# Attention with a convolved score map: maxima taken and placed per query half, and query taps spread over the head groups

## The chip, the cores and the metric

One NeuronCore of a Trainium2 chip runs the whole kernel. The metric is the device time of one execution in microseconds, median of several. The notation: TensorE is PE (PEld its weight loads), VectorE is DVE, ScalarE is ACT, GpSimd is POOL, SyncE is SP; "q" behind a name is the queue on which an engine issues transfers.

## The reference

Input x has 2 sequences of 1024 tokens with 256 features. After a layer norm, `q`, `k` and `v` are made for 16 heads of 16 features. The score map of each head, with everything above the diagonal set to 0, is convolved with a 3x3 kernel of that head (a softmax over nine numbers made from a context), masked causally and put through a softmax:

```python
attn = einsum('bhqd,bhkd->bhqk', q, k) * scale
attn0 = where(mask, 0.0, attn)
attn = conv(attn0, kernels[b, h])          # 3x3, zero padded, one kernel per sequence and head
attn = where(mask, -inf, attn)
p = softmax(attn, axis=-1)
out = einsum('bhqk,bhkd->bhqd', p, v)
```

A projection with a residual follows, and a feed-forward part that routes each token to experts, twice.

## The kernel before

The program has three blocks with a barrier between them. `block1` makes `qT`, `kT` (features on partitions), `vaug` (v with a column of ones), the tap weights `kerP`, and writes the keys of unit 0 to DRAM and loads them. `block2` (L631) is attention and holds the whole change. `block3` is projection, routing and experts; it reads attention's output from DRAM.

Attention works on 4 units `u` of 8 heads and, inside, on 8 groups `g` of 4 heads (two groups a unit). The convolution is moved to the query side. For each half unit `n = 2u + half` (512 queries) `taps` (L1047) on VectorE makes three shifted combinations of the query by nine operations, each `1 x 512` per partition: three scalings (L1062) and six multiply-adds (L1068). ScalarE rounds them (`round_q`, L883) to `qhi`, VectorE takes what is left, `qlo` (`low_parts`, L1074). SyncE writes both parts to DRAM and reads them back with other partitions as `Q1` (high part, 8 slots of 1024 queries) and `Q2` (low part), with `K` the shifted keys in two parts. `Q1` has one more row, `MROW`, for the negated maximum of each query.

The two keys nearest to the diagonal, where the mask cuts the 3x3 window, have scores of their own. GpSimd's `prepare` (L832) makes their products `dprod`, ten operations per half unit, after rounding the unit's keys (`khi`, `klo`); the ring item `diag` sums them over features on TensorE, 32 matmuls of 8 columns each (L952), and VectorE copies them to `d01`.

A softmax needs a maximum first. For each group 48 `max` items (`CHUNKS`: 4 heads, 8 query tiles, key chunks of 512) are one matmul each (L960), with 128 to 512 columns, whose row maximum VectorE takes (L1095 where the mask bears on it, L1099 elsewhere). `finish_max` (L1123) folds them with the diagonal scores and negates; `turn_m` transposes them (L965), VectorE copies them to `mrow` (L1104), and ScalarE's queue issues one transfer (`place_max`, L911) into `MROW`. `own_exps` and GpSimd's `own_terms` (L857) make the diagonal's own part of the output.

The main loop of a group has 12 slots, in this order of (query half, key tile): half 0 with key tiles 0 to 3, then half 1 with key tiles 4 to 7 and 0 to 3. In a slot TensorE makes scores for 4 heads (L994 with 97 rows, L995, and a mask matmul L999), in slots 0 to 3 with 512, 384, 256 and 128 columns, and then weighs v with the exponentials of the slot before (L1014); ScalarE makes the exponentials (L898), two heads at a time.

Between the scores TensorE takes ring items, which go through 3 PSUM banks (`RB`; 7 in the prologue) in one fixed order that `stage_ring` (L696) writes out for TensorE and VectorE alike. For group `g` it holds the 48 `max` items of group `g + 1`, six a slot in slots 2 to 9, `turn_m` in slot 10, the transposed outputs (`out`, slots 3 and 7), and `diag` of the next unit in slot 1 of odd groups. In the prologue (`g = -1`) all 48 items of group 0 come before the first score. The taps of the next unit stand in VectorE's order in the even groups 0, 2 and 4: half 0 in slots 0 to 2, half 1 in slots 6 to 8, three operations a slot, low parts in slots 5 and 11. SyncE's order is written out in `load_kq1`, `load_q2`, `load_vprev`, `write_high`, `write_low` and `write_ao`.

## Time and profile before

| | us |
|---|---|
| median of 3 runs | 1100.94 (1093.5, 1100.94, 1101.89) |
| the profiled execution | 1094.08 |
| its span, first to last instruction | 1092.3 |
| attention: first scores to last output | 183.7 to 606 |
| prologue of attention: first tap to first score | 120.7 to 183.7 |
| mean granted clock of TensorE | 0.856 |

A view of stretches gives for each engine the microseconds in which it was busy and, in brackets, how many instructions; PEclk is the granted clock, 1.00 for 2.4 GHz and 0.50 for 1.2 GHz. In a timeline a row is its start, its length, the engine, the line, the operation, output<-inputs with shapes and a count; in square brackets stands how long the engine sat idle before and who ended it.

### The profile page before, as it was taken

Reading aid. Unit: us, or ns where it says so; the run is one execution under the profiler, and the core shown is the slowest. Engines: PE = TensorE matmul, PEld = TensorE weight load, DVE = VectorE, ACT = ScalarE, POOL = GpSimd, SP = SyncE. Lnnn points to the kernel's source line nnn. Section 1 sums busy time; section 2 is a strip of 40 time slices with the busy share of each in tenths; the row PEclk is TensorE's granted clock in tenths of the full one; section 3 lists DMA queues with packets and bytes.
Section 4 is the critical chain, followed back from the end, with each engine's and each line's share of the span. In section 5 each row is a group of like instructions: output and inputs, shape, how many; then the busy total and the mean of one; then the engine's idle time right before and its main releaser. Section 6 shows DMA issues by size and latency. Waiting matters only on the chain. (4 is left out here: it accounts for less than half of the span.)

```text
span 1092.3 us, 17124 instructions
## 1 busy us (share of the span) xinstructions
PE 899.4 (82%) x5320; PEld 661.0 (61%) x5320; DVE 639.5 (59%) x1690; ACT 421.2 (39%) x739; POOL 410.4 (38%) x421
## 2 busy tenths in 40 slices
PE   4768347999999999999999503598999999999992
PEld 2456135556555565556555303488888888888892
DVE  6951576593848485948460294664746466475434
ACT  0423101333432443343446323245446446544441
POOL 6111373442061405240110260335465454647541
PEclk8777755678967898889999855699999999999997
DMA  7061162037253715471610662122134114414524
GB/s 270 17 175 36 63 181 70 29 115 195 54 150 130 201 51 146 145 201 52 175 49 11 225 252 77 35 88 98 54 122 141 59 69 141 140 55 142 172 69 135
DMA packets 84798, 125.36 MB, mean 115 GB/s; under 512 B 26468, under 2 KB 56935, under 8 KB 84583
## 3 DMA queue, kind: packets, MB, share of 16 engines
q1 hardware_dynamic: 75494, 99.96, 30.4%
q0 software_dynamic: 8832, 24.13, 6.5%
q8 instruction: 52, 0.85, 0.3%
q14 instruction: 36, 0.29, 0.1%
q10 hardware_dynamic: 384, 0.13, 0.0%
HBM read 82.62 MB, written 41.44 MB: 114 GB/s over the span
## 5 line engine op out<-in xcount | busy, mean ns | idle before, releaser
L898 ACT ACTIVATE Pt<-spair 128x1024 f32<-128x1024 f32 (+1 forms) x192 | 155.0, 812 | 250.7 <-PE spair L999 194.6
L960 PE MATMUL ring<-K,Q 96*128 96x512 f32 (+2 forms) x356 | 152.4, 459 | 42.1 <-DMA Q<-q_parts_scratch 35.9
L1095 DVE CUSTOM_DVE_ANT_0 ring<-ring,max_mask 128x512 f32<-128x512 f32 (+3 forms) x268 | 135.1, 526 | 76.0 <-PE ring L960 75.0
L994 PE MATMUL spair<-Q,K 97*128 97x512 f32 (+3 forms) x384 | 158.0, 411 | 4.9 <-DMA Q<-mrow 2.6
L995 PE MATMUL spair<-Q,K 96*128 96x512 f32 (+3 forms) x384 | 144.5, 376 | 0.0
L1612 POOL DMA_INDIRECT y_tokens<-yo,y_row x92 | 97.5, 1060 | 118.4 <-ACT yo L1816 106.5
L960 PEld LDWEIGHTS ring<-K,Q 96*128 96x128 f32 x356 | 76.3, 228 | 90.4 <-DVE mx L1095 35.9
L1604 POOL DMA_INDIRECT xd<-x_tokens,x_row x92 | 101.7, 1106 | 69.0 <-DVE x_row L2065 42.1
L2181 DVE TENSOR_TENSOR xTlo<-xb,xThi 128x256 fp32r<-128x256 f32 x92 | 39.0, 424 | 150.1 <-ACT xThi L1847 149.6
L994 PEld LDWEIGHTS spair<-Q,K 97*128 97x128 f32 x384 | 83.1, 216 | 31.6 <-ACT Pt L898 14.8
L1835 ACT ACTIVATE h<-hb 128x512 f32<-128x512 f32 x92 | 55.0, 598 | 106.7 <-PE hb L1720 106.7
L1014 PE MATMUL pv<-Pt,vaug 128*32 128x512 f32 (+3 forms) x768 | 92.2, 556 | 0.9
L995 PEld LDWEIGHTS spair<-Q,K 96*128 96x128 f32 x384 | 82.3, 214 | 5.3
L864 POOL TENSOR_TENSOR esum<-e 128x32 f32<-128x32 f32 x8 | 2.0, 252 | 206.2 <-ACT e L909 206.0
L1720 PE MATMUL hb<-w1hi,xThi 128*128 x184 | 61.4, 415 | 21.2 <-DVE xTlo L2181 18.5
L1099 DVE TENSOR_REDUCE mx<-ring 128x1 f32<-128x512 f32 x88 | 60.5, 688 | 24.2 <-PE ring L960 23.6
L999 PE MATMUL spair<-mask_k,identb 128*128 128x130 bf16 (+2 forms) x288 | 70.8, 246 | 0.0
L1742 PE MATMUL yb<-w2hi,hThi 128*128 x368 | 67.1, 304 | 1.8 <-ACT yo L1816 0.9
L2176 DVE TENSOR_TENSOR hTlo<-tb,hThi 128x512 fp32r<-128x512 f32 x92 | 63.6, 691 | 8.3 <-ACT hThi L1841 3.6
L1816 ACT COPY yo<-yb 128x256 f32<-128x256 f32 x92 | 34.4, 374 | 80.3 <-PE yb L1742 79.7
L1742 PE MATMUL yb<-w2lo,hThi 128*128 x368 | 59.0, 283 | 0.0
L1720 PE MATMUL hb<-w1hi,xTlo 128*128 x184 | 58.9, 402 | 0.0
(325 smaller groups left out, 1724.5 us busy)
## 6 DMA issues: line engine op xcount, KB each, us to landing
K<-k_parts_scratch SPq DMA_DIRECT2D x64, 192.0 KB, 4.5
Q<-q_parts_scratch SPq DMA_DIRECT2D x64, 192.0 KB, 5.3
Q<-q_parts_scratch SPq DMA_DIRECT2D x128, 96.0 KB, 2.7
yg<-y_tokens SPq DMA_DIRECT2D x32, 256.0 KB
q_parts_scratch<-qhi SPq DMA_DIRECT2D x8, 768.0 KB, 3.7
q_parts_scratch<-qlo SPq DMA_DIRECT2D x8, 768.0 KB, 4.1
w1lo<-in_w1T SPq DMA_DIRECT2D x8, 512.0 KB, 9.0
w2lo<-in_w2T SPq DMA_DIRECT2D x8, 512.0 KB, 9.7
```

The source lines that it names most:

```text
L898: nc.scalar.activation(Pt[:, n % 2, 2 * pair:2 * pair + 2, off:QB], spair[pair][:, :, off:QB], ACT.Exp).then_inc(p_ready, 1)
L960: last = nc.tensor.matmul(bank[:, 0:hi - lo], Q1[0:MROW, slot, qt * P:(qt + 1) * P], K[0:MROW, slot, lo:hi], start=True, stop=True)
L994: nc.tensor.matmul(bank[:, o:QB], K[:, slot, keys], Q1[:, slot, q0:q1], start=True, stop=False)
L995: last = nc.tensor.matmul(bank[:, o:QB], K[0:MROW, slot, keys], Q2[:, qb, h, o:QB], start=False, stop=not masked)
L999: last = nc.tensor.matmul(bank[:, a:b_], identb[:], mask_k[:, ma - kt * P:mb - kt * P], start=False, stop=True)
L1014: last = nc.tensor.matmul(pv[32 * h:32 * h + 32, off:QB], vaug[:, c0:c0 + 32], Pt[:, n % 2, h, off:QB], start=(kt == FIRST_KT[qb]), stop=( ...
L1095: nc.vector.tensor_tensor_reduce(bank[:, 0:width], bank[:, 0:width], max_mask[:, QB - diag:QB - diag + width], 1.0, -BIG, ALU.add, ALU.max ...
L1604: pool.indirect_dma_start(xd[:, n % XB, :], None, xs_d[ph % B], at, bounds_check=T - 1).then_inc(xd_in[n % XB], 16)
L1612: pool.indirect_dma_start(ys_d[ph % B], at, yo[:, n % SL, :], None, bounds_check=2 * T + NTILE * P - 1).then_inc(y_out[n % SL], 16)
L1720: last = nc.tensor.matmul(hb[n % 2][:], xT[a][:, n % 2, c * P:(c + 1) * P], w1[b_][:, c, bass.ds(at, F)], start=(m == 0), stop=(m == 3 * D ...
L1742: last = nc.tensor.matmul(yb[:], hT[a][:, n % 2, f * P:(f + 1) * P], w2[b_][:, f, bass.ds(at, D)], start=(m == 0), stop=(m == 3 * FC - 1))
L2176: eng.tensor_tensor(hT[1][:, n % 2, :], tb[n % 2][:], hT[0][:, n % 2, :].bitcast(F32), ALU.subtract).then_inc(hlo_done, 1)
```

## The change

- The maxima of a group are two lists: `LOW`, 16 items of the lower 512 queries, and `HIGH`, 32 of the upper ones. Each half has its fold, its `nm`, its transposition (`turn`), its `mrow`, its semaphore, and a placing of four transfers, one for each head.
- In the prologue stand the 16 low items, the diagonal of half 0, the low `turn`, and 12 of the high items of group 0. Its other 20 high items stand in slots 0 to 2 of group 0, the diagonal of half 1 in slot 1, and the high fold in slot 3.
- In a later group the slots 3 to 6 hold the low items of the next group, slots 7 to 11 hold 26 of its high items, and the other 6 stand in slots 0 and 1 of its own turn, with the high fold and `turn` in slot 2. `out(g, 0)` moves from slot 7 to 8. The scores of slot 0 wait for the low row alone, those of slot 4 for the high one.
- `diag` is two items per unit, 16 matmuls each, in slots 3 and 4 of odd groups.
- Of the taps, group 0 keeps two halves; groups 1 to 4 take one each, over slots 0 to 6, with rounding in slot 7 and low parts in slot 10.
- GpSimd's `prepare` is called per half unit and never starts before both first tap halves are done; `own_terms(g)` stands in group `g` itself. Half 1's tap buffers in the prologue are no more in `Pt` but in `own`, `vprev`, `oT` and `ao`, for which the load of `vprev` and the first output copy get waits.
- SyncE loads the lower half of `Q1` for group 0 right after the first write has landed, and the upper half after the second; its order is rewritten.

```diff
...
-CHUNKS = [(h, qt, c) for h in range(GH) for qt in range(TB) for c in range((qt * P) // QB + 1)]
+HQ = QB // P
+LOW = [(h, qt, 0) for h in range(GH) for qt in range(HQ)]
+HIGH = [(h, qt, c) for h in range(GH) for qt in range(HQ, TB) for c in range(2)]
+SPLIT = {0: 12}
+LOW_AT, HIGH_AT = (4, 4, 4, 4), (6, 5, 5, 5, 5)
+FINISH_LOW = 8
+TAP_HALVES = {0: (2, 3), 1: (4,), 2: (5,), 3: (6,), 4: (7,)}
+TAP_STEPS = {0: (0, 1), 1: (2, 3), 2: (4,), 3: (5,), 4: (6,), 5: (7,), 6: (8,)}
...
+def finish_high_at(g):
+    return 3 if g == 0 else 2
+def split_of(g):
+    return SPLIT.get(g, sum(HIGH_AT))
...
+        nm = sb("nm", [P, 2, GH, HQ])
+        mrow = [sb(f"mrow{half}", [GH * HQ, P]) for half in range(2)]
...
-        vprev = sb("vprev", [P, TB, GH, HD])
-        own = sb("own", [P, 2, TB, GH, HD])
+        own3 = sb("own3", [P, 3, QB])
+        own = own3[:, 0:2, :].rearrange("p w (t h d) -> p w t h d", t=TB, h=GH)
+        vprev = own3[:, 2, :].rearrange("p (t h d) -> p t h d", t=TB, h=GH)
...
+            return own3[:], oT[:, 0, :], oT[:, 1, :], ao[:].rearrange("p w k h d -> p (w k h d)")
...
+            if g < 0:
+                low = [("max", 0, c) for c in LOW]
+                out += [(0, it) for it in low[:-HQ] + [("diag", 0, 0)] + low[-HQ:]]
+                out += [(1, ("turn", 0, 0))]
+                out += [(1, ("max", 0, c)) for c in HIGH[:split_of(0)]]
+                return out
+            left = HIGH[split_of(g):]
+            first = finish_high_at(g)
+            per = -(-len(left) // first)
+            out += [(n // per, ("max", g, c)) for n, c in enumerate(left)]
+            if g == 0:
+                out.append((1, ("diag", 0, 1)))
             if g >= 1:
                 out.append((3, ("out", g - 1, 1)))
+            if nxt < NG:
+                if nxt % 2 == 0:
+                    out += [(3 + half, ("diag", nxt // 2, half)) for half in range(2)]
+                out += spread(3, LOW_AT, [("max", nxt, c) for c in LOW])
+                out.append((FINISH_LOW + 1, ("turn", nxt, 0)))
+            out.append((FINISH_LOW, ("out", g, 0)))
+            if nxt < NG:
+                out += spread(3 + len(LOW_AT), HIGH_AT, [("max", nxt, c) for c in HIGH[:sum(HIGH_AT)]])
+            out.append((first, ("turn", g, 1)))
...
+                u, r = g // 2, HD * (GH * (g % 2) + h)
+                for part in range(2):
+                    sp.dma_start(Q1[part * KROWS:(part + 1) * KROWS, GH * (g % 2) + h, cols].bitcast(F32),
+                                 qs_d[0, u, r:r + HD, :, cols]).then_inc(done, 16)
...
-                sp.wait_ge(qlo_out, 32 * (u + 1))
+                sp.wait_ge(qlo_out, 16 * (2 * u + qb + 1))
...
                 if g >= 1:
                     sp.wait_ge(own_ready, 3 * g)
+                else:
+                    sp.wait_ge(dprod_ready, 4)
+                    sp.wait_ge(qlo_ready, 2)
...
             write_high(0)
+            sp.wait_ge(qhi_out, 16)
+            for h in range(GH):
+                load_q1(0, h, slice(0, QB), q1_low_in)
+            write_high(1)
             write_low(0)
-            write_high(1)
-            load_kq1(0)
+            sp.wait_ge(qhi_out, 32)
+            for h in range(GH):
+                load_q1(0, h, slice(QB, T), kq1_in[h])
+            load_q2(0, 0)
             write_low(1)
+            load_vprev(0)
+            load_q2(0, 1)
             load_kq1(1)
-            load_q2(0, 0)
-            load_q2(0, 1)
-            load_vprev(0)
             for g in range(NG):
+                halves = TAP_HALVES.get(g, ())
                 if g + 1 < NG and g >= 1:
                     load_kq1(g + 1)
                 if g >= 1:
                     write_ao(g - 1, 1)
-                if g + 1 < NG:
-                    load_vprev(g + 1)
-                more = g % 2 == 0 and g // 2 + 1 < NU
-                if more:
-                    write_high(g + 2)
-                    write_low(g + 2)
+                if g == 0:
+                    write_high(halves[0])
+                    write_low(halves[0])
                 if g + 1 < NG:
                     load_q2(g + 1, 0)
+                    load_vprev(g + 1)
+                if halves:
+                    write_high(halves[-1]) if g else None
                 write_ao(g, 0)
-                if more:
-                    write_high(g + 3)
-                    write_low(g + 3)
+                if halves:
+                    None if g else write_high(halves[-1])
+                    write_low(halves[-1])
                 if g + 1 < NG:
                     load_q2(g + 1, 1)
...
+            def round_keys(u):
+                if u > 1:
+                    pool.wait_ge(k_out, 32 * (u - 1))
+                nc.gpsimd.tensor_copy(khi[:], kT[:, u, :]).then_inc(khilo_ready, 1)
+                pool.wait_ge(khilo_ready, 2 * u - 1)
+                nc.gpsimd.tensor_tensor(klo[:], kT[:, u, :], khi[:].bitcast(F32),
+                                        ALU.subtract).then_inc(khilo_ready, 1)
...
+            def prepare(n):
...
+                u, half = divmod(n, 2)
                 if u:
...
+                    pool.wait_ge(ring_full, ring_index[("diag", u - 1, half)] + 1)
+                t0 = half * QB
+                pool.wait_ge(taps_done, max(n + 1, 2))
+                q_, a1, a2, b2 = tap_buffers(n)
...
+                    pool.wait_ge(dprod_ready, 2 * n + kind + 1)
...
                 nc.gpsimd.tensor_tensor(own[:, w], own[:, w], vprev[:], ALU.add).then_inc(own_ready, 1)
             prepare(0)
-            own_terms(0)
+            prepare(1)
             for g in range(NG):
-                if g % 2 == 0 and g // 2 + 1 < NU:
-                    prepare(g // 2 + 1)
-                if g + 1 < NG:
-                    own_terms(g + 1)
+                halves = TAP_HALVES.get(g, ())
+                if halves and halves[0] % 2 == 0:
+                    round_keys(halves[0] // 2)
+                own_terms(g)
+                for n in halves:
+                    prepare(n)
         @block.scalar
...
+                if g == 0:
+                    act.wait_ge(dprod_ready, 4)
...
-            def place_max(g):
...
+            def place_max(g, half):
...
-                act.dma_start(Q1[MROW:MROW + 1, s0:s0 + GH, :].bitcast(F32), mrow[:]).then_inc(mrow_in, 16)
+                for h in range(GH):
+                    act.dma_start(Q1[MROW:MROW + 1, s0 + h, half * QB:(half + 1) * QB].bitcast(F32),
+                                  mrow[half][h * HQ:(h + 1) * HQ, :]).then_inc(mrow_in[half], 16)
             round_q(0)
             round_q(1)
-            place_max(0)
-            own_exps(0)
+            place_max(0, 0)
             for g in range(NG):
                 for i in range(NI):
...
                         turn_out(g, 0)
-                    if g % 2 == 0 and g // 2 + 1 < NU and i in (HALF_SLOTS - 2, 2 * HALF_SLOTS - 2):
-                        round_q(2 * (g // 2 + 1) + i // HALF_SLOTS)
-                if g + 1 < NG:
-                    place_max(g + 1)
-                    own_exps(g + 1)
+                    if i == finish_high_at(g):
+                        place_max(g, 1)
+                        own_exps(g)
+                    if i == FINISH_LOW + 1 and g + 1 < NG:
+                        place_max(g + 1, 0)
+                    if g == 0 and i in (4, 10):
+                        round_q(TAP_HALVES[0][i // 6])
+                    if g and g in TAP_HALVES and i == 7:
+                        round_q(TAP_HALVES[g][0])
...
+                    _, u, half = it
+                    pe.wait_ge(dprod_ready, 2 * (2 * u + half + 1))
                     for kind in range(2):
-                        for k in range(TB):
-                            col = (kind * TB + k) * UH
-                            last = nc.tensor.matmul(bank[:, col:col + UH], dprod[:, kind, k * P:(k + 1) * P],
+                        for k in range(HQ):
+                            col = (kind * HQ + k) * UH
+                            t0 = (half * HQ + k) * P
+                            last = nc.tensor.matmul(bank[:, col:col + UH], dprod[:, kind, t0:t0 + P],
...
-                    if (qt, c) == (0, 0):
+                    if g == 0 and (h, qt, c) == LOW[0]:
+                        pe.wait_ge(q1_low_in, 16 * 2 * GH)
+                    elif (qt, c) == ((HQ, 0) if g == 0 else (0, 0)):
                         pe.wait_ge(kq1_in[slot], 64 * (g // 2) + 32)
...
+                elif it[0] == "turn":
+                    _, g, half = it
+                    pe.wait_ge(nm_ready, 2 * g + half + 1)
+                    last = nc.tensor.transpose(bank[0:GH * HQ, 0:P], nm[:, half].rearrange("p h t -> p (h t)"), ident[:])
...
-                if i == 0:
-                    pe.wait_ge(mrow_in, 16 * (g + 1))
                 if kt == FIRST_KT[qb]:
+                    pe.wait_ge(mrow_in[qb], 16 * GH * (g + 1))
                     pe.wait_ge(q2_in[qb], 128 * (g + 1))
...
+                    items = [it for it in stage_items(g, i) if it[0] != "turn" or it[2] == 0]
...
+                    _, u, half = it
+                    ins = nc.vector.tensor_copy(d01[:, :, half * HQ:(half + 1) * HQ, :],
+                                                bank[:, 0:2 * HQ * UH].rearrange("p (c t h) -> p c t h", c=2, t=HQ))
...
+                    if half == 0:
+                        s.mark(nc.vector.tensor_scalar(d01[:, 1, 0, :], d01[:, 1, 0, :], first_neg[:, 0:1], None, ALU.add))
...
+                        dve.wait_ge(mrow_in[half], 16 * GH * g)
+                    nc.vector.tensor_copy(mrow[half][:], bank[0:GH * HQ, 0:P]).then_inc(ring_free, 1)
...
+            def finish_max(g, half):
                 hh = GH * (g % 2)
+                cols = slice(half * HQ, (half + 1) * HQ)
                 dv = [d01[:, k, :, hh:hh + GH] for k in range(2)]
-                last = max(ring_index[("max", g, CHUNKS[-1])], ring_index[("diag", g // 2)])
+                last = max(ring_index[("max", g, (HIGH if half else LOW)[-1])], ring_index[("diag", g // 2, half)])
                 dve.wait_ge(ring_free, last + 1)
...
+                m = mx[:, :, cols]
+                if half:
+                    s.link(nc.vector.tensor_tensor(m, m, mx[:, :, TB:TB + HQ], ALU.max))
                 for k in range(2):
-                    s.link(nc.vector.tensor_tensor(mx[:, :, 0:TB], mx[:, :, 0:TB],
-                                                   dv[k].rearrange("p t h -> p h t"), ALU.max))
+                    s.link(nc.vector.tensor_tensor(m, m, dv[k][:, cols].rearrange("p t h -> p h t"), ALU.max))
...
+                    dve.wait_ge(ring_full, ring_index[("turn", g - 1, half)] + 1)
+                nc.vector.tensor_scalar(nm[:, half].bitcast(F32R), m, -1.0, None, ALU.mult).then_inc(nm_ready, 1)
+            def own_scores(g):
+                hh = GH * (g % 2)
+                dve.wait_ge(nm_ready, 2 * g + 2)
...
-                    ins = nc.vector.tensor_tensor(e01[:, g % 2, k], dv[k], nm[:].rearrange("p h t -> p t h"), ALU.add)
-                    s.mark(ins) if k == 0 else ins.then_inc(dless_ready, 1)
+                    for half in range(2):
+                        cols = slice(half * HQ, (half + 1) * HQ)
+                        ins = nc.vector.tensor_tensor(e01[:, g % 2, k, cols], d01[:, k, cols, hh:hh + GH],
+                                                      nm[:, half].rearrange("p h t -> p t h"), ALU.add)
+                        s.mark(ins) if k + half < 2 else ins.then_inc(dless_ready, 1)
...
             taps(0, range(9))
-            taps(1, range(3))
+            taps(1, range(9))
             low_parts(0)
-            taps(1, range(3, 9))
-            low_parts(1)
             for it in stage_items(-1, 0):
                 ring_give(it)
-            finish_max(0)
-            for it in stage_items(-1, NI):
+            finish_max(0, 0)
+            ring_give(("turn", 0, 0))
+            low_parts(1)
+            for it in stage_items(-1, 1)[1:]:
                 ring_give(it)
             for g in range(NG):
-                more = g % 2 == 0 and g // 2 + 1 < NU
-                n0 = 2 * (g // 2 + 1)
+                halves = TAP_HALVES.get(g, ())
                 for i in range(NI):
                     items = stage_items(g, i)
-                    half, third = divmod(i, HALF_SLOTS)
-                    if i == LAST_MAX + 1 and g + 1 < NG:
-                        finish_max(g + 1)
-                    for m in range(max(len(items), 3)):
+                    if i == finish_high_at(g):
+                        finish_max(g, 1)
+                        own_scores(g)
+                    if i == FINISH_LOW and g + 1 < NG:
+                        finish_max(g + 1, 0)
+                    if g == 0:
+                        n, steps = halves[i // 6], range(3 * (i % 6), 3 * (i % 6) + 3) if i % 6 < 3 else ()
+                    else:
+                        n, steps = (halves[0], TAP_STEPS.get(i, ())) if halves else (0, ())
+                    for m in range(max(len(items), len(steps))):
                         for it in items[m:m + 1]:
                             ring_give(it)
-                        if more and half < 2 and third < 3 and m < 3:
-                            taps(n0 + half, [3 * third + m])
-                    if more and half < 2 and third == HALF_SLOTS - 1:
-                        low_parts(n0 + half)
+                        for step in steps[m:m + 1]:
+                            taps(n, [step])
+                    if g == 0 and i in (5, 11):
+                        low_parts(halves[i // 6])
+                    if g and halves and i == 10:
+                        low_parts(halves[0])
             for it in stage_items(NG, 0):
                 ring_give(it)
```

## Rows read from the trace of the kernel before

**Rows 1.** The page: busy us (share of the span) and instructions

```profile
PE 899.4 (82%) x5320; PEld 661.0 (61%) x5320; DVE 639.5 (59%) x1690; ACT 421.2 (39%) x739; POOL 410.4 (38%) x421
```

**Rows 2.** The chain that ended last, in time: start us, us, what

```profile
610.62 5.12 DMA xn<-attn_scratch
```

**Rows 3.** Stretches: length us; PE, PEld, DVE, ACT, POOL busy (instructions); PEclk, DMA share, GB/s

```profile
126.20:150.70 24.50, 0.00 (x0) 0.00 (x0) 17.78 (x11) 2.94 (x2) 23.55 (x15) 0.50 0.37 125
150.70:183.70 33.00, 26.69 (x82) 20.45 (x82) 27.98 (x98) 0.26 (x1) 7.13 (x7) 0.50 0.62 155
183.70:248.00 64.30, 61.41 (x282) 36.26 (x282) 44.20 (x111) 22.85 (x28) 32.28 (x25) 0.69 0.23 75
248.00:300.30 52.30, 52.09 (x317) 32.40 (x317) 32.92 (x107) 20.49 (x27) 5.47 (x7) 0.90 0.46 119
300.30:364.70 64.40, 58.86 (x285) 35.13 (x285) 43.79 (x113) 23.23 (x29) 31.45 (x25) 0.76 0.46 135
364.70:415.80 51.10, 50.61 (x317) 31.92 (x317) 32.90 (x107) 20.48 (x27) 5.29 (x7) 0.93 0.46 120
415.80:473.60 57.80, 52.76 (x285) 31.68 (x285) 42.74 (x113) 23.02 (x29) 31.18 (x25) 0.85 0.51 149
473.60:523.00 49.40, 48.47 (x301) 31.71 (x301) 29.63 (x101) 19.30 (x25) 4.45 (x5) 0.93 0.46 120
523.00:571.00 48.00, 46.49 (x303) 27.06 (x302) 29.09 (x99) 21.56 (x30) 4.63 (x6) 1.00 0.45 116
571.00:606.00 35.00, 34.24 (x236) 19.10 (x236) 2.36 (x8) 20.50 (x27) 2.50 (x3) 1.00 0.09 24
```

**Rows 4.** Timeline 120 to 143 us, VectorE and GpSimd

```profile
120.69 0.48 DVE L1062 TENSOR_SCALAR qf<-qT,kerP 128x512 f32<-128x512 f32 x1 [17.53 <-issue]
...
126.11 3.12 DVE L1062 TENSOR_SCALAR Pt<-qT,kerP 128x512 f32<-128x512 f32 x3
...
126.28 1.27 POOL L850 TENSOR_TENSOR dprod<-qf,kT 128x512 f32<-128x512 f32 x1 [20.54 <-DVE qf L1068]
...
131.89 9.75 DVE L1068 SCALAR_TENSOR_TENSOR Pt<-qT,kerP,Pt 128x512 f32<-128x512 f32 x6
```

**Rows 5.** Timeline 127 to 197 us: transfers, first maximum, diagonal, slots 0 and 3

```profile
127.73 0.58 SPq L740 DMA_DIRECT2D q_parts_scratch<-qhi  x1
...
146.82 3.61 SPq L766 DMA_DIRECT2D Q<-q_parts_scratch  x8
...
150.74 1.11 PE L960 MATMUL ring<-K,Q 96*128 96x128 f32 x3 [32.14 <-DMA Q<-q_parts_scratch]
...
168.77 4.42 PE L952 MATMUL ring<-sumsel,dprod 128*128 128x8 f32 x20
...
183.70 0.80 PE L994 MATMUL spair<-Q,K 97*128 97x512 f32 x1 [2.55 <-DMA Q<-mrow]
...
196.89 0.27 PE L994 MATMUL spair<-Q,K 97*128 97x128 f32 x1
```

**Rows 6.** The page: issues of one line, count, KB each, us to landing

```profile
q_parts_scratch<-qhi SPq DMA_DIRECT2D x8, 768.0 KB, 3.7
```

**Rows 7.** Maxima (L960, L1095, L1099) in the prologue and in group 1

```profile
150.70:183.70 33.00, 19.84 (x48) 13.49 (x48) 0.50 0.62 155
...
248.00:300.30 52.30, 19.31 (x72) 0.90 0.46 119
...
248.00:300.30 52.30, 8.26 (x12) 0.90 0.46 119
```

**Rows 8.** The row's placing (mrow): issue on ScalarE's queue, ns, and landing

```profile
L915 ACTq DMA_DIRECT2D Q<-mrow x8: 510/522/610, 181.5 to 568.7; - x8
...
DMA to landing us min/median/max: 2.1/2.2/3.0
```

**Rows 9.** A stretch of 4 us in group 1, columns as in rows 3

```profile
252.00:256.00 4.00, 4.00 (x30) 3.61 (x29) 0.52 (x2) 0.38 (x2) 0.63 (x1) 0.82 0.86 234
```

**Rows 10.** Timeline: the first maximum in group 2

```profile
308.21 0.30 PE L960 MATMUL ring<-K,Q 96*128 96x128 f32 x1 [1.48 <-DMA Q<-q_parts_scratch]
```

89 lines of the change are left out of this document (23 added, 66 removed).

## The prediction

> **What bounds the kernel now.** I read the page's busy shares first [rows 1], then the chain that ended last [rows 2], then the stretches by stage [rows 3], and only then single instructions. TensorE is busy 82% of the span, more than any other engine. The chain's first long piece starts at 610.6 us, when the output of attention is read back: block 3 has a chain of its own behind attention and nothing of it is changed, so a microsecond taken from attention should come off the end. The reader is to see three things in [rows 3]. First, 24.5 us in which TensorE does nothing and 33.0 us in which it runs at clock 0.50, before the first score. Second, group 6 (523 to 571 us), with 48 maxima matmuls and no taps, takes 48.0 us at clock 1.00; group 7, with no maxima, 35.0 us. Third, groups 0, 2 and 4, which also carry two tap halves each, take 64.3, 64.4 and 57.8 us at 0.69, 0.76 and 0.85; groups 1, 3 and 5 take 52.3, 51.1 and 49.4 us. Attention lasts 371 us if every group had the pace of group 6 (7 x 48 + 35); it lasts 422. The 51 us between are time at half clock and waits for VectorE, which is busy 43 to 44 us in the groups with taps and 29 to 33 us elsewhere.
>
> **The start of attention.** Now: taps of half 0 end at 126.1 us, 5.4 us after their start. Then GpSimd begins its products, and the same nine operations of half 1 take 3.1 + 9.75 = 12.9 us on VectorE, 2.4 times as long [rows 4]. The Q1 loads start at 146.8 us, behind the write of half 1, the first maximum at 150.7 [rows 5].
> After the change GpSimd's first wait is for both halves, so taps of half 1 run alone: 126.1 + 5.4 = 131.5 us. The write of half 0 is issued at 127.7 and its landing takes 3.7 us [rows 6], so the eight half-width Q1 loads go from 131.4, eight by 0.45 us (3.61 for 8) to 135.0; they land some 3.9 us after issue, the time from 146.82 to 150.74. All eight are waited for, so the first low maximum starts near 138.5 us, 12 us earlier. In front of it VectorE has only the low part of half 0 (2.8 us, to 134.3), which is hidden.
> Twelve low maxima follow. A maximum costs VectorE (19.31 + 8.26)/48 = 0.57 us on average [rows 7]; the low ones are narrower, 0.45 (my estimate from that mean): to 144.5. Then the diagonal half: it needs ten operations of GpSimd, whose fifteen between 126.2 and 150.7 us took 23.55 us while VectorE was busy [rows 3], 1.57 each, 15.7 for ten; with less beside them I take 15: 131.5 + 15 = 146.5. Its 16 matmuls cost 4.42/20 = 0.22 us each at half clock [rows 5]: 150.0. Four low maxima 1.8, the fold and the negation 0.7, transposition and copy 0.7: 153.2. Four row transfers on ScalarE's queue, 0.52 each to issue and 2.2 to land [rows 8], give 157.5. Beside them VectorE rounds the low part of half 1 (2.4) and reduces twelve high maxima (12 x 0.57 = 6.8): 162.4; TensorE is three ring banks ahead, 161. So group 0 starts at 161 us instead of 183.7: **22.7 us earlier**. SyncE's queue carries a new wait here: the load of vprev waits for all products of GpSimd (131.5 + 2 x 15 = 161.5), and the upper half of Q2 and group 1's Q1 stand behind it, 16 issues by 0.45 us, landed near 173. TensorE needs them in slots 4 and 3, near 183; 10 us of cover, and if GpSimd were that much slower each microsecond would show.
>
> **Group 0.** It takes the work over. Slots 0 to 2 lasted from 183.7 to 196.9 with six maxima [rows 5]. They now have 20 (14 more; at half clock TensorE spends 19.84/48 = 0.41 us on one [rows 7]: 5.7) and half a diagonal (16 x 0.22 = 3.5): 22.4 us. VectorE needs 20 x 0.57 + 5.4 for taps = 17 us beside it, hidden. Slots 3 to 11 have the same 42 maxima and one tap half as now, 51.1 us. New is the upper row: the fold stands in slot 3 and slot 4 reads the row, so TensorE waits 0.3 + 4 x 0.52 + 2.2 = 4.6 us with only the weighing beside it; I take 4. Group 0 ends at 161 + 22.4 + 51.1 + 4 = 238.5 instead of 248.0: **9.5 us left of the 22.7**. Bounds: -22.7 if clock and length are as now, 0 if the clock stays at a half.
>
> **Groups 1 to 4: the taps.** The six tap halves were in three groups, three steps in each of six slots, where VectorE had six maxima (3.4 us) besides: 5.4 us of work in a slot that TensorE does in 4.0 (48.0/12). Now each of groups 1 to 4 carries one half, one or two steps a slot, in slots with two to four maxima: 2.5 to 3.5 us. Two peaks stay: slot 8 with five maxima, the fold and an output (some 5.5), and slot 10 with the low part (1.75 + 2.9), 2 us over the pace together, some of it taken up by three ring banks. I charge 2.5 us per half. The diagonals of groups 1, 3 and 5 cost 4.3, 3.1 and 1.4 us over group 6 now; they become two pieces of 16 matmuls in slots 3 and 4, and I charge 0.5 us each. Group 1: 51.0; 2: 50.5; 3: 51.0; 4: 50.5: 203.0 against 225.6 now, **22.6 us less**. Bounds: a tap half costs now (64.3 - 48)/2 = 8.2 to (57.8 - 48)/2 = 4.9 us; at 4.9 each, with the diagonals as now, groups 1 to 4 take 192 + 19.6 + 7.4 = 219; at 6.5 each 225, no gain. At nothing, 192.
> The clock is the larger part of this. In group 1 it was 0.82 on average from 252 to 256 us, on its way to a half, although the profile has TensorE busy in all 4.00 us of the stretch [rows 9]; what ran there were the diagonal's 32 matmuls of eight columns. In the groups with taps it fell where VectorE was late.
> The Trainium skill (TensorE: Matmul & The Clock Gate, section The HAM clock gate) has the clock depend on how busy the engine has been. Read by busy time alone, the fall in group 1 would not have come, and with fuller slots 0 and 1 groups 1 to 4 would stay at full clock, 192 us and a total near 1055; the row speaks against so plain a reading.
>
> **Groups 5 to 7 and small edits.** Six high maxima of each group go into slots 0 and 1 of its own turn. At 13.0/48 = 0.27 us each at full clock they add 1.6 us to group 7 (35.0 to 36.6) and change the others by nothing. Group 5 gains 0.5, half of a diagonal's cost. Two rows of four transfers each take the place of one transfer; ScalarE's queue issues for 2.1 us at a time, with the exponentials of the next slot behind it and TensorE's scores two slots on behind those. The upper row lands before slot 4 only if TensorE's slot 3 (scores, four maxima, weighing, four transpositions; some 4.5 us) is as long as issue, landing and the four small operations of own scores ahead of the copy (2.1 + 2.2 + 0.7 = 5.0). I charge 0.5 us for each of seven groups: 3.5; the end is rival (c). That the row at a group's start comes two slots earlier gains nothing, since the weighing of the last slot stands there too. The wait for loads in slot 2 (1.48 us in group 2 [rows 10], some less in two later groups) goes, since low maxima start in slot 3; group 6's pace holds such a wait already, so I credit 1.9 in all. GpSimd's own terms move into their own group, four operations, hidden up to the output in slot 8. Sum: 1.6 - 0.5 + 3.5 - 1.9 = 2.7, **3 us more**.
>
> **Sum.** -9.5 - 22.6 + 3 = -29.1. The profiled execution took 1094.1 us (1092.3 span and 1.8 around it): 1065. The three runs have 1093.5, 1100.9 and 1101.9, so the profiled one lies 6.9 us under the median; I add half of it, 3.4: **1068 us**.
>
> **Rivals.** (a) *The clock holds.* The spread taps and the split diagonal leave groups 1 to 4 at the pace of group 6, and group 0 returns to full clock early and lasts 67 us. For it: group 6 has it with 29 us of VectorE work. Against: 41 us in the new groups. -20 - 33 + 1: 1042 in the profile, 1045.
> (b) *A tap half costs what it cost.* Each of four groups loses the clock once, as groups 1 and 3 do without taps now. Against it: those groups recover within 9 us. At 5.7 a half, with the diagonals as now, they take 192 + 22.8 + 7.4 = 222.2, 3.4 less: -9.5 - 3.4 + 3, 1084 in the profile, 1088.
> (c) *Slower: the upper row.* In each group TensorE waits at slot 4 for the upper maxima row. Price: 5 us of stall and then a stretch at half clock as in group 1 (255 to 264 us, 4.5 us lost), 9.5 in seven groups less the 0.5 charged: +63; total 1065 + 63 = 1128. It decides once the loss passes 4.2 us a group beyond what I charge (29.1/7). Against it: slot 3 covers most of the 5 us, and group 6 kept clock 1.00 through its short waits.
> (d) *The start does not move*, because vprev's wait holds the upper Q2 back or the first loads are slow; group 0 then ends at 183.7 + 22.4 + 51.1 + 4 = 261, 13 late: +13 - 22.6 + 3, 1087 in the profile, 1091.
>
> **How the numbers follow.** Forecast 0.45, own range 1056 to 1080; (a) 0.25; (b) 0.15; (c) 0.08; (d) 0.07. The range from 1044 to 1092 leaves out (c), part of (d) and the lower tail of (a). About 1%, 11 us, is what a measurement can tell from no change: faster by more, 0.45 + 0.25 + half of (b) and a little of (d), 0.80; within it 0.12; slower 0.08.
>
> **What would show it.** First low maximum near 138.5 us, group 0's first score near 161 and its end near 238; the second tap half 5.4 us long; groups 1 to 4 of 50 to 51 us, clock 0.9 or more; VectorE near 41 us in each; a short wait of TensorE for the maxima row in slot 4, 4 us in group 0. Wrong if group 0 lasts over 85 us, if groups 1 to 4 are over 55, or if the row's wait is over 3 us in each group.

## Result and the profile after

The changed kernel takes 1125.07 us (1124.2 to 1133.23, four runs) against 1100.54 (1093.5 to 1101.89, four): ratio 1.0253, 95% interval 1.0188 to 1.0317. The profiled execution has a span of 1123.1 us at a mean granted clock of 0.840. A ratio leaves out runs more than 1.5% above the fastest of the same kernel; a median has all of them. The forecast was 1068, faster; rival (c), the upper row, had 1128.

The start of attention in the trace after (start us, us, engine, line, operation, count, idle time before and what ended it):

```profile
131.41 1.11 PE L1018 MATMUL ring<-K,Q 96*128 96x128 f32 x3 [18.04 <-DMA Q<-q_parts_scratch]
...
140.64 3.55 PE L1008 MATMUL spair<-sumsel,dprod 128*128 128x8 f32 x16 [5.35 <-POOL dprod L900]
...
157.47 0.63 PE L1051 MATMUL spair<-Q,K 97*128 97x512 f32 x1
```

The reader is to see the low maxima at 131.4 us and the first score at 157.5, where the kernel before had 150.7 and 183.7 [rows 3, 5]. The lead is there. Then the head groups, one stretch each, with the columns of [rows 3]:

```profile
157.47:233.85 76.38, 69.59 (x313) 41.87 (x313) 51.66 (x148) 23.05 (x28) 30.95 (x26) 0.68 0.29 91
233.85:294.52 60.67, 56.70 (x322) 35.58 (x318) 42.70 (x119) 21.93 (x28) 19.60 (x15) 0.83 0.46 127
294.52:352.74 58.22, 50.58 (x290) 29.98 (x286) 38.80 (x115) 21.81 (x28) 19.20 (x16) 0.85 0.50 135
352.74:414.30 61.56, 55.52 (x322) 35.01 (x318) 39.71 (x118) 21.88 (x28) 15.81 (x14) 0.83 0.42 114
414.30:471.31 57.01, 51.13 (x290) 30.43 (x287) 38.99 (x115) 21.93 (x28) 15.80 (x14) 0.85 0.50 138
471.31:529.06 57.75, 56.08 (x322) 35.50 (x318) 32.77 (x108) 20.56 (x27) 3.54 (x4) 0.82 0.38 98
529.06:583.12 54.06, 49.91 (x290) 29.78 (x286) 31.77 (x105) 20.45 (x27) 3.54 (x4) 0.87 0.38 98
583.12:632.50 49.38, 46.25 (x251) 26.17 (x247) 7.78 (x26) 20.76 (x28) 3.55 (x4) 0.76 0.06 16
```

Group 0 ends at 233.9 instead of 248.0, 14 us ahead. Groups 1 to 7 take 398.7 us, in [rows 3] 358. (Groups here run from first score to first score; [rows 3] cut group 6 at 523, its first score is at 525.45, so by this measure group 5 was 50.9 and group 6 45.6 us.) Of these 41 us TensorE is idle for 18 and busy for 23 more. Time not at full clock, as length x (1 - PEclk) / 0.5, is 135 us in groups 1 to 7; in the kernel before, worked out in the same way, 73. Even group 7, with no taps and no maxima of a next group, takes 49.4 instead of 35. Behind attention, where nothing was changed, the profiled execution took 490.6 us against 485.5 (486.0 to 491.7 in the experiments), so some 5 of its 31 us more are not the change's.

The longest waits in the trace after name the place (us in total, times, longest):

```profile
PEld spair L1051 <- issue: 44.6, 27, 5.1
PE spair L1051 <- issue: 22.6, 7, 4.8
ACT e L959 <- issue: 17.2, 5, 4.3
```

L1051 is the score matmul that reads the maxima row. Around slot 4 of group 2:

```profile
302.44 0.59 SPq L134 DMA_DIRECT2D K<-k_parts_scratch  x1
...
303.89 0.28 DVE L1164 COPY mrow<-ring 16x128 f32<-16x128 f32 x1 [1.20 <-PE ring L1023]
...
304.20 2.60 ACTq L966 DMA_DIRECT2D Q<-mrow  x4
...
307.84 1.05 SPq L786 DMA_DIRECT2D Q<-q_parts_scratch  x2
...
312.88 0.77 PE L1051 MATMUL spair<-Q,K 97*128 97x512 f32 x1 [4.80 <-issue]
```

The four transfers of the upper row are issued by 306.8, and TensorE goes on at 312.9, 6.1 us later. In [rows 8] a row landed in 2.2 us, at DMA shares of 0.03 to 0.68 in those stretches and ahead of the next group's K and Q1 loads; here the sixteen K and Q1 loads of the next group, 192 KB each, are under way and the DMA share is 1.01. In group 7, where nothing is loaded, the same four are issued by 595.2 and TensorE resumes at 596.75. The trace's semaphore records settle what is waited for: in all eight groups the last record of the row's four transfers stands 0.1 us before TensorE goes on, and the upper half of `Q2`, the other load that slot 4 waits for, had landed 8.7 to 14.4 us earlier in groups 1 to 7. Behind the wait stands half clock. The stretches of group 7:

```profile
588.00:592.00 4.00, 4.00 (x34) 2.18 (x32) 2.38 (x11) 2.45 (x4) 0.00 (x0) 1.00 0.01 2
592.00:596.00 4.00, 2.55 (x29) 1.83 (x25) 1.46 (x5) 0.81 (x4) 0.39 (x2) 1.00 0.12 28
596.00:600.00 4.00, 3.25 (x9) 1.72 (x10) 0.00 (x0) 0.87 (x2) 3.15 (x3) 0.52 0.03 7
...
616.00:620.00 4.00, 4.00 (x19) 2.71 (x18) 1.19 (x4) 1.16 (x2) 0.00 (x0) 0.50 0.12 27
620.00:624.00 4.00, 4.00 (x27) 2.19 (x20) 0.00 (x0) 2.86 (x3) 0.00 (x0) 0.99 0.03 6
```

A wait of 2.2 us, then 24 us at 0.50 with TensorE busy almost throughout: the clock costs several times what the wait does. In two groups the wait is not the first cause. In groups 1 and 5 the clock fell at 248.0 and 483.5 us, 3.3 and 2.1 us after the first diagonal half had begun and before the wait, which ran from 249.2 to 251.0 and from 486.8 to 488.0. Group 1:

```profile
244.00:248.00 4.00, 4.00 (x41) 3.53 (x40) 3.78 (x13) 0.91 (x3) 0.90 (x2) 1.00 1.03 241
248.00:252.00 4.00, 2.14 (x8) 1.00 (x4) 1.37 (x6) 0.00 (x0) 2.64 (x3) 0.50 1.04 238
```

### The profile page after: what moved, and what is told of

It reads as the page before. It is cut to its first block and busy times, and to the rows that moved or that the text cites. A ratio compares the mean times of both kernels' runs of the same rounds, so it can differ in the third digit from the quotient of the medians.

```text
span 1123.1 us, 17298 instructions
## 1 busy us (share of the span) xinstructions
PE 915.8 (82%) x5328; PEld 670.0 (60%) x5328; DVE 644.3 (57%) x1742; ACT 421.9 (38%) x739; POOL 403.6 (36%) x421
## 5 line engine op out<-in xcount | busy, mean ns | idle before, releaser
L1018 PE MATMUL ring<-K,Q 96*128 96x256 f32 (+3 forms) x377 | 170.1, 469 | 32.9 <-DMA Q<-q_parts_scratch 20.6
L1155 DVE CUSTOM_DVE_ANT_0 ring<-ring,max_mask 128x512 f32<-128x512 f32 (+3 forms) x281 | 142.5, 526 | 90.2 <-PE ring L1018 88.0
L1051 PE MATMUL spair<-Q,K 97*128 97x512 f32 (+3 forms) x384 | 166.0, 432 | 24.8 <-issue 22.6
L1052 PE MATMUL spair<-Q,K 96*128 96x512 f32 (+3 forms) x384 | 152.6, 397 | 0.0
L1018 PEld LDWEIGHTS ring<-K,Q 96*128 96x128 f32 x377 | 87.0, 237 | 73.7 <-DVE mx L1155 30.1
L1051 PEld LDWEIGHTS spair<-Q,K 97*128 97x128 f32 x384 | 87.0, 227 | 66.8 <-issue 44.6
L1052 PEld LDWEIGHTS spair<-Q,K 96*128 96x128 f32 x384 | 87.3, 227 | 6.0
L1159 DVE TENSOR_REDUCE mx<-ring 128x1 f32<-128x512 f32 x96 | 66.1, 688 | 30.3 <-PE ring L1018 30.0
L1056 PE MATMUL spair<-mask_k,identb 128*128 128x130 bf16 (+2 forms) x288 | 74.2, 257 | 0.0
L1056 PEld LDWEIGHTS spair<-mask_k,identb 128*128 128x128 bf16 x288 | 32.5, 113 | 54.1 <-issue 50.7
```

The lines of the kernel that those rows point to most:

```text
L1018: last = nc.tensor.matmul(bank[:, 0:hi - lo], Q1[0:MROW, slot, qt * P:(qt + 1) * P], K[0:MROW, slot, lo:hi], start=True, stop=True)
L1051: nc.tensor.matmul(bank[:, o:QB], K[:, slot, keys], Q1[:, slot, q0:q1], start=True, stop=False)
L1052: last = nc.tensor.matmul(bank[:, o:QB], K[0:MROW, slot, keys], Q2[:, qb, h, o:QB], start=False, stop=not masked)
L1056: last = nc.tensor.matmul(bank[:, a:b_], identb[:], mask_k[:, ma - kt * P:mb - kt * P], start=False, stop=True)
L1155: nc.vector.tensor_tensor_reduce(bank[:, 0:width], bank[:, 0:width], max_mask[:, QB - diag:QB - diag + width], 1.0, -BIG, ALU.add, ALU.max ...
L1159: nc.vector.tensor_reduce(mx[:, h, col:col + 1], bank[:, 0:width], X, ALU.max).then_inc(ring_free, 1)
```

## Experiments

Each kernel ran 4 times or more (e12 10, e16 and e17 12 times). Each group time is from one execution, the profiled one. Each ratio is against the kernel before on the same chip; e1 to e4 shared a chip, as did e5 to e8, e9 and e10, e11 and e12, e13 to e15, e16 and e17. Across these sets the ratios are compared, not the times (1% is 11 us).

| kernel | us | ratio (95%) |
|---|---|---|
| changed | 1125.1 | 1.025 (1.019 to 1.032) |
| e1 upper row early | 1111.6 | 1.015 (1.006 to 1.024) |
| e2 e1, tap halves together | 1126.0 | 1.027 (1.020 to 1.034) |
| e3 changed, wait filled | 1120.0 | 1.017 (1.005 to 1.029) |
| e4 e1, all high of group 0 first | 1109.6 | 1.015 (1.006 to 1.024) |
| e5 e1, fold and output apart | 1108.5 | 1.012 (1.003 to 1.021) |
| e6 e1, diagonal in slots 1 and 2 | 1110.5 | 1.019 (1.008 to 1.030) |
| e7 maxima even, low first | 1137.2 | 1.041 (1.033 to 1.050) |
| e8 e7, tap halves together | 1153.3 | 1.054 (1.046 to 1.062) |
| e9 maxima head after head | 1125.2 | none given |
| e10 e9, tap halves together | 1121.6 | 1.021 (1.009 to 1.034) |
| e11 e1, diagonal in slots 6 and 10 | 1112.5 | 1.019 (1.007 to 1.032) |
| e12 e11 and e5 | 1106.2 | 1.011 (1.005 to 1.017) |
| e13 e12, diagonal left out | 1079.5 | 0.990 (0.981 to 0.998) |
| e14 e12, diagonal whole | 1105.2 | 1.015 (1.005 to 1.025) |
| e15 e12, diagonal in quarters | 1109.5 | 1.019 (1.011 to 1.028) |
| e16 e12, low from slot 4 | 1098.2 | 1.009 (1.005 to 1.014) |
| e17 e16, all high of group 0 first | 1094.4 | 1.010 (1.006 to 1.015) |

### The upper row: e1, e3, e4

e1 takes all 32 high maxima of the next group in slots 7 to 11 and folds and places the upper row in slot 0 of its own group, four slots ahead of its reader.

```
-LOW_AT, HIGH_AT = (4, 4, 4, 4), (6, 5, 5, 5, 5)
+LOW_AT, HIGH_AT = (4, 4, 4, 4), (6, 7, 7, 6, 6)
...
-    return 3 if g == 0 else 2
+    return 3 if g == 0 else 0
...
```

> From the changed kernel: all 32 high maxima of a group stand in the group before it (slots 7 to 11), and the high fold, transposition and row placing stand in slot 0 of the group's own turn instead of slot 2 (group 0 unchanged). Theory A (TensorE's wait for the upper row at slot 4 and the half clock behind it make the change slower): the wait of 2 to 5 us at slot 4 is gone in groups 1 to 7, slots 4 to 11 fall from 38 to 43 us to 31 to 35, the groups with taps last 48 to 53 us, the whole some 50 to 60 us less than the changed kernel's 1125, near 1070. Theory B (taps and small pieces in every group keep VectorE late and the clock low): the wait goes but slots 4 to 11 stay near 40 us, the whole within 20 us of 1125.

The wait at slot 4 is gone in groups 1 to 7. Slots 0 to 3 of groups 2 to 6 fall from 16 to 18.4 us to 12 to 14.2, and group 6 is now a group at full clock:

```profile
239.58:311.77 72.19, 66.99 (x322) 41.90 (x318) 42.61 (x120) 21.93 (x28) 15.68 (x14) 0.72 0.38 109
...
473.61:531.44 57.83, 56.06 (x323) 35.15 (x319) 32.29 (x109) 20.57 (x27) 3.55 (x4) 0.85 0.37 97
531.44:578.00 46.56, 44.77 (x290) 26.60 (x286) 31.21 (x106) 20.46 (x27) 3.56 (x4) 1.00 0.46 114
578.00:614.00 36.00, 34.37 (x241) 19.10 (x237) 4.07 (x19) 20.60 (x28) 3.56 (x4) 1.00 0.07 20
```

Groups 5 to 7 take 140 us instead of 161; but group 1 takes 72 instead of 61, and groups 1 to 4 gain only 3.5 us together. The ratio falls by 0.010, and the total lies within theory B's 20 us of the changed kernel, far from A's 1070. The row's wait is real and is not all.

e3 leaves the changed kernel as it is and puts 20 matmuls of 512 columns, read by nobody, at the end of slot 3 of groups 1 to 7.

```
...
+            if g:
+                out.append((3, ("fill", g)))
...
```

> The changed kernel with 20 matmuls of 512 columns added at the end of slot 3 of groups 1 to 7 (their result is not used; some 4.3 us at full clock), so TensorE works where it waited for the upper row. Theory A with the clock as the larger part of the price: slots 4 to 11 fall from 38 to 43 us to 32 to 36 with the clock near 1.00, and the whole gets 15 to 40 us shorter although work is added. If the wait itself is the price: slots 4 to 11 as in the changed kernel, the whole 0 to 15 us longer. Theory B: as the latter.

20 matmuls more in each of seven groups and the kernel is not slower: 1.017 against 1.025, intervals overlapping. Its trace shows that the clock pays for them. Groups 5 and 7:

```profile
473.25:528.50 55.25, 54.82 (x342) 36.14 (x339) 32.81 (x109) 20.47 (x27) 3.55 (x4) 0.94 0.39 103
...
584.92:626.20 41.28, 40.36 (x271) 24.23 (x267) 7.95 (x27) 20.62 (x28) 3.57 (x4) 1.00 0.07 19
```

Group 7 has 4.8 us of matmuls more and takes 41.3 us instead of 49.4, all at full clock. The wait is gone in groups 1, 3, 5 and 7 and 0.5 to 1.5 us long in the others; groups 1 to 7 take 382.9 us instead of 398.7, and the time not at full clock falls from 135 to 54 us. So TensorE's idleness in the wait costs the clock behind it, not the late row as such. What is left of the first theory's 15 to 40 us is 5 by the medians, as group 0, where nothing was filled, took 4.9 us more in this execution and the first score came 4.6 later.

e4 is e1 with all high maxima of group 0 ahead of its first score (`SPLIT = {0: 32}`).

> As e1_high_early, and all 32 high maxima of group 0 stand in the prologue, its high fold in slot 2. Moves work between prologue and group 0 alone. Group 0 starts 11 us later than in e1_high_early; if the wait at its slot 4 (4 us) and its half clock are the price of the early start it lasts 15 to 20 us less, the whole 4 to 9 us faster than e1_high_early; if work is only moved, equal within 3 us.

The first score comes at 168.5 instead of 157.4, group 0 lasts 69.5 instead of 82.2 and ends at 238.0 instead of 239.6. The total is e1's: work only changed its side of the first score.

### The taps: e2, e8

e2 is e1 with the two tap halves of a pair in groups 0, 2 and 4 again, three steps in each of six slots; e8 is the same edit on e7.

```
-TAP_HALVES = {0: (2, 3), 1: (4,), 2: (5,), 3: (6,), 4: (7,)}
+TAP_HALVES = {0: (2, 3), 2: (4, 5), 4: (6, 7)}
```

> As e1_high_early, but the tap halves stand again two in each of groups 0, 2 and 4, three steps in each of slots 0 to 2 and 6 to 8, as before the change. Theory A: spreading helps as forecast, so this is 10 to 20 us slower than e1_high_early, groups 2 and 4 at 58 to 64 us, 1 and 3 at 48 to 50. Theory B: faster than e1_high_early by 5 us or more.

> e7_even with the two tap halves of a pair of groups together in groups 0, 2 and 4, three steps in each of six slots, as in the kernel before. Theory: six maxima and three steps are 5.4 us of VectorE in a slot that TensorE does in 4.0, so groups 2 and 4 take 60 and more while groups 1 and 3 take 49 to 51: 12 to 18 us over e7_even. Rival 'a tap half costs the same wherever it is': within 5 us of e7_even.

14.4 and 16.1 us more. Spreading the taps helps, as forecast, in both orders. The groups are not as forecast: those without taps, 1 and 3, take 61.7 and 62.6 us in e2 and 66.6 and 61.1 in e8, where 48 to 51 were expected, so the gain is shown and the way it comes about is not.

### Places inside a group: e5, e6, e7, e9, e10

In groups 2 to 4 of e1 the clock still fell behind slot 8, where VectorE has the low fold, the output and seven high maxima while GpSimd makes its products:

```profile
396.56 1.16 DVE L1195 TENSOR_TENSOR mx<-mx,d 128x16 f32<-128x16 f32 x2
397.75 0.96 DVE L1198 TENSOR_SCALAR nm<-mx 128x16 fp32r<-128x16 f32 x1
398.62 0.16 DVE L1175 TENSOR_TENSOR rl<-ring,esum 128x16 f32<-128x16 f32 x1
```

e5 puts the fold one slot ahead of the output (`FINISH_LOW = 7`, output left in slot 8).

> The kernel of e1_high_early, with the fold of the low maxima of the next group one slot earlier (7) and their transposition in slot 8, while the output of slot 8 stays; e1 had both in slot 8. e1 ran 1111.6 us, and its TensorE fell to clock 0.50 for 8 to 12 us behind slot 8 in groups 1 to 5. Theory 'two things in one slot': VectorE is late only because the fold (2.1 us in three small operations beside GpSimd) and the output (1.3 us) stand in front of the same slot's maxima. Apart, the falls behind slot 8 go in most groups, 4 us each: 1090 to 1098 us. Rival 'the whole second half is too full' (26 to 32 wide maxima in slots 7 to 11, whatever their order): the fall only moves by a slot, within 5 us of e1: 1107 to 1117.

Group 2 takes 48.9 us (54.6 in e1), but groups 3, 4 and 5 take 60 to 64, and the ratio stays (1.012 against 1.015, within the intervals): one fall went, others came (this profile, 1119.8 us, is the slowest of four). e6 moves the two diagonal halves to slots 1 and 2.

> The kernel of e1_high_early, with the two diagonal halves of groups 1, 3 and 5 in slots 1 and 2 instead of 3 and 4. In e1's group 1 TensorE computed 16 matmuls of the diagonal at 249.8 us, then waited 2.5 us for a load, and ran at clock 0.50 from 255 to 288 us; that group took 72.2 us, the later ones 52 to 58. Theory 'diagonal and load wait together lose the clock': apart, group 1 takes 58 to 62 us, groups 3 and 5 lose 1 to 3 each: 1093 to 1101 us. Rival 'each alone is enough': group 1 stays at 68 or more, total 1107 to 1115.

Group 1 takes 59.6 us as the first theory wanted, and group 3, where the two halves stand at 356.5 and 361.2 us and no wait beside them, takes 68.2 instead of 54.9: half clock from 365 to 400, TensorE busy 4.00 of each 4.00 us but at the end. The total stays. e7 spreads the maxima six a slot over slots 2 to 9.

```
...
+LOW_AT, HIGH_AT = (6, 6, 4), (2, 6, 6, 6, 6, 6)
+FINISH_LOW = 6
...
```

> The steady groups with the maxima as evenly as in the kernel before: all 48 of the next group in slots 2 to 9, six a slot, the low ones first, the low fold in slot 6, the output in slot 7, the diagonal halves in slots 1 and 2, the high fold in slot 0 of the group itself; the prologue, group 0's own order and the spread taps are those of the changed kernel. Theory: the whole loss of the changed kernel against its forecast lies in the order inside the groups (the row of slot 4 and the crowded slots 7 to 11), not in the split of maxima or in the spread taps. Then groups 1 to 6 last 49 to 52 us each and the total is 1062 to 1080 us, under the kernel before (1098 to 1101). Rival 'small operations and eight transfers a group cost it anyway': groups 1 to 4 stay at 55 or more, total 1095 to 1110.

Wrong by 57 us or more, and the reason is seen in its group 6, which has neither taps nor a diagonal:

```profile
553.00:557.00 4.00, 3.32 (x22) 1.54 (x20) 0.00 (x0) 2.62 (x5) 1.27 (x3) 1.00 1.00 247
557.00:561.00 4.00, 2.79 (x22) 1.77 (x22) 2.20 (x8) 1.25 (x3) 2.28 (x2) 1.00 1.04 229
561.00:565.00 4.00, 2.39 (x20) 2.21 (x20) 3.11 (x12) 0.77 (x2) 0.00 (x0) 1.00 1.03 248
565.00:569.00 4.00, 3.16 (x18) 1.94 (x18) 2.37 (x10) 0.00 (x0) 0.00 (x0) 0.82 1.07 277
569.00:573.00 4.00, 4.00 (x19) 2.24 (x18) 1.32 (x5) 1.76 (x2) 0.00 (x0) 0.50 0.41 82
```

The low maxima of all four heads stand in slots 2 to 4, the loads come head by head (2.3 us of SyncE's queue each), and TensorE walks behind them at DMA share 1.0 until the clock falls. The kernel before goes head after head and needs a new one every two slots. This is a price of "low half first" that no step of the prediction had. e9 restores that order (twelve maxima of a head together, six a slot, low fold in slot 10), e10 the taps with it.

```
...
-                out += spread(3, LOW_AT, [("max", nxt, c) for c in LOW])
...
+                out += [(3 + n // 7 if g == 0 else 2 + n // 6, ("max", nxt, c)) for n, c in enumerate(CHUNKS)]
...
```

> The prologue, the three first slots of group 0 and the spread taps of the changed kernel, with the steady groups' maxima in the order of the kernel before: head after head, all twelve of one head before the next, six a slot in slots 2 to 9, the output of slot 7, the whole diagonal in slot 1, the low fold and row in slot 10, and only the high fold and row in slot 0 of the group itself. In e7_even all low maxima of four heads stood in slots 2 to 4, and TensorE waited for one head's loads after the other (2.9 us, and busy 2.39 to 3.32 of 4.00 us from 553 to 569 in its group 6); in the kernel before a new head is needed only every two slots. Theory 'the order itself': taking the low halves of all heads first asks for every head's loads early and leaves narrow work where the score matmuls are narrow too, and this, with the row of slot 4, ate the gain. Then groups 1 to 6 take 50 to 53 us each and the total is 1070 to 1085 us, 15 to 25 under the kernel before. Rival 'two rows and two folds a group cost it wherever they stand': groups 1 to 6 at 56 or more, 1100 or over.

> e9_old_order with the two tap halves together in groups 0, 2 and 4, as in the kernel before: what is left of the change is the start of attention and the two half rows. Theory: spreading the taps is worth 10 to 18 us here as between e1 and e2 (14.4 us) and e7 and e8 (16.1 us), so this takes 1085 to 1098 us, at or a little under the kernel before. Rival 'in this order the peaks do not matter': within 5 us of e9.

Neither theory came. In e9 groups 1 to 6 take 58.6, 63.1, 57.1, 54.7, 52.4 and 46.7 us, group 0 takes 91 (82 in e1), and a new wait stands at each group's end (TensorE busy 2.42 to 2.44 of 4.00 us at 306, 426 and 534 us):

```profile
305.18 2.41 ACTq L965 DMA_DIRECT2D Q<-mrow  x4
...
307.69 1.94 ACT L945 ACTIVATE Pt<-spair 128x1024 f32<-128x1024 f32 x2 [3.00 <-PE spair L1055]
...
309.68 1.06 PE L1070 MATMUL pv<-Pt,vaug 128*32 128x512 f32 x8 [1.56 <-ACT Pt L945]
```

It is not the low row that is waited for: TensorE waits for the exponentials of slot 11, and these stand behind the row's four issues, 2.4 us, on ScalarE's queue. e10 is no slower than e9, against e2 and e8 and within its rival's 5 us; the runs of both spread over 22 to 27 us, so this pair settles nothing on the taps.

### The diagonal: e11 to e15

e11 puts the halves in slots 6 and 10, e12 that and e5's fold.

```
...
-                    out += [(3 + half, ("diag", nxt // 2, half)) for half in range(2)]
+                    out += [(6, ("diag", nxt // 2, 0)), (10, ("diag", nxt // 2, 1))]
...
```

> The kernel of e1_high_early with the diagonal halves of groups 1, 3 and 5 in slots 6 and 10 instead of 3 and 4. In e5 the clock fell to 0.50 right behind the two halves of group 5 (493.5 and 499.5 us) and stayed there until 530, in e6 behind those of group 3 (356.5 and 361.2) until 400, each with TensorE busy 4.00 of every 4.00 us. Theory 'the diagonal's small matmuls cost the clock where the work beside them is narrow': among the wider maxima of slots 6 and 10 they cost their own time only. Then groups 1, 3 and 5 take 50 to 55 us (72, 55 and 58 in e1) and the total is 1080 to 1095. Rival 'a fall behind the diagonal is as likely there': one or two of the three groups at 60 or more, 1100 to 1112.

> e11_diag_late with the low fold in slot 7 and its transposition in slot 8, the output staying in slot 8, as in e5_fold_apart. e5's group 2, with a tap half, took 48.9 us, as little as a group without taps in the kernel before; its other groups fell behind the diagonal or behind a load wait. Theory: both causes apart, groups 1 to 5 take 49 to 54 us and the total is 1072 to 1090, under the kernel before. Rival 'the fold's place does not matter': within 6 us of e11.

e11: the rival. e12: 6.3 us under e11, where its rival had at most 6 and its theory 1072 to 1090 us in all. Its groups 2 and 4, with a tap half and no diagonal, take 50.8 and 49.8 us; its groups 1, 3 and 5, with one, 68.1, 60.0 and 58.2. Behind every one of its six halves the clock falls. The pieces of group 5, and the clock behind the first:

```profile
494.17 1.90 PE L1008 MATMUL ring<-sumsel,dprod 128*128 128x8 f32 x16
...
518.11 1.85 PE L1008 MATMUL ring<-sumsel,dprod 128*128 128x8 f32 x16
```

```profile
490.00:494.00 4.00, 4.00 (x30) 2.26 (x26) 2.72 (x10) 2.56 (x4) 0.00 (x0) 1.00 1.09 286
494.00:498.00 4.00, 4.00 (x31) 3.71 (x30) 1.14 (x5) 0.60 (x1) 0.00 (x0) 0.80 0.25 44
498.00:502.00 4.00, 4.00 (x20) 2.24 (x19) 1.90 (x8) 0.60 (x1) 0.00 (x0) 0.50 0.00 0
```

Busy 4.00 of 4.00 us in all three, no wait, and the clock goes. It does not always go. The same sixteen records left the clock at 1.00 in group 3 of e1, at three of the five halves of e11 that began at full clock, and in group 5 of e4:

```profile
482.68 1.90 PE L1008 MATMUL ring<-sumsel,dprod 128*128 128x8 f32 x16
...
487.06 1.90 PE L1008 MATMUL ring<-sumsel,dprod 128*128 128x8 f32 x16
```

```profile
472.71:522.72 50.01, 48.25 (x323) 30.23 (x319) 32.18 (x109) 20.46 (x27) 3.56 (x4) 1.00 0.43 112
```

e13 leaves out seven of each half's eight matmuls (each of the eight is two records) in groups 1, 3 and 5, so the later head groups lack diagonal terms.

```
...
-                    for kind in range(2):
-                        for k in range(HQ):
+                    for kind in range(1 if u else 2):
+                        for k in range(1 if u else HQ):
...
```

> The kernel of e12 with all but one of the eight matmuls of each diagonal half of groups 1, 3 and 5 left out (places, copies and waits stay), so six pieces of 1.9 us each go; the diagonal terms of the later head groups are then not computed. Theory 'the small matmuls lose the clock': the falls behind slots 6 and 10 go, groups 3 and 5 take 48 to 50 us (60.0 and 58.2 in e12), group 1 falls by 8 or so (68.1): 27 to 32 us less than e12's 1106, 1072 to 1080. Rival 'only their own time': 6 x 1.9 = 11 us less, 1094 to 1098.

1079.5 us, with that work left out 1.0% under the kernel before (0.2 to 1.9%), and on the same chip 25.7 us less than e14, which computes the whole diagonal; seven eighths of six pieces of 1.9 us are 10 us of own time. Groups 3 and 5 of e13:

```profile
374.50:423.57 49.07, 45.46 (x294) 27.28 (x290) 38.32 (x119) 21.81 (x28) 15.86 (x14) 1.00 0.52 144
...
476.14:524.62 48.48, 45.63 (x294) 27.36 (x290) 31.46 (x109) 20.45 (x27) 3.56 (x4) 1.00 0.50 112
```

Clock 1.00 in both. (The profiled execution, 1095 us, is the slowest of five: in its group 2 TensorE waited 1.55 us for a load at 321 us and then ran at half clock until 353.) So in this family the small matmuls cost some 16 us beyond their own time, 5 for each of three diagonals on average.

> The kernel of e12 with both diagonal halves in slot 6, one after the other, so there is one place a group pair instead of two. Theory 'each piece that stands alone costs a fall of its own': one fall instead of two, 4 to 5 us less in each of groups 1, 3 and 5: 1090 to 1096. Rival 'it is the sum of small matmuls that counts': as e12, 1102 to 1110.

> The kernel of e12 with the diagonal of groups 1, 3 and 5 in eight pieces of two matmuls, one in each of slots 3 to 10, instead of two pieces of eight. Theory: half a microsecond of small matmuls among wide ones does not lose the clock, so it is nearly e13 with 11 us of matmuls back: groups 3 and 5 take 50 to 53, total 1082 to 1090, under the kernel before. Rival 'small matmuls cost it in any portion': as e12, 1102 to 1110.

Both rivals: 1105 and 1110. Whole (both halves in slot 6), in halves or in quarters, one in each of slots 3 to 10, the total is the same. So the split is not what costs; the diagonal is, and the kernel before pays for it too: in its groups 1, 3 and 5 the clock is under full for 10, 7 and 7 us. Why it gets away with so little, and e12 does not, stays open.

### The loads: e16, e17

e16 is e12 with the low maxima in slots 4 to 6 (6, 5, 5), behind the loads; e17 adds e4's edit.

> The kernel of e12 with the 16 low maxima of the next group in slots 4 to 6 (6, 5, 5) instead of 3 to 6 (4 each); the high ones stay in slots 7 to 11. In e12 TensorE waited 2.98 us for the first head's loads in slot 3 of group 1, 0.81 and 0.58 in group 2, 1.22 and 0.58 in group 4. Theory 'the low halves come before their loads': those waits go, group 1 takes 56 to 60 us instead of 68, groups 2 and 4 stay at 50: 1092 to 1100 us. Rival 'slot 3 empty loses the clock as the wait did': as e12, 1102 to 1112.

> e16 with all 32 high maxima of group 0 ahead of its first score and its upper row in slot 2, as in e4_all_high_first, where group 0 ended at 238.0 us instead of 239.6 (e1) or 245.7 (e12). Theory: 3 to 7 us less than e16, 1086 to 1096, at or under the kernel before. Rival: group 0 only changes its shape, within 3 us of e16.

The two measures disagree. By the ratios, 1.009 and 1.010 against e12's 1.011, nothing changed and both are 1% behind the kernel before. By the medians of all runs both are level with it, 1098.2 and 1094.4 against 1099.1, where e12 was 1.0% behind (1106.2 against 1095.7). The runs of the kernel before spread from 1075.9 to 1117.3, and the ratio counts 8 of these 23. So whether e16 and e17 lose 1% or nothing stays open. Between themselves, on one chip with 12 runs each, e17 is 3.8 us faster by the medians, 3.2 by the means with an uncertainty of 3.0, so theory and rival are not told apart. Of e16's theory groups 2 and 4 came, at 50.3 and 50.2 us with one load wait of 0.70 us in group 4, and group 1 did not. It keeps 67.4 us, and a load wait:

```profile
251.98 0.44 PE L1018 MATMUL ring<-K,Q 96*128 96x128 f32 x1 [1.94 <-DMA Q<-q_parts_scratch]
```

Groups 2 to 6 take 50.3, 59.1, 50.2, 56.7 and 46.2 us, and slots 0 to 3 are 11.2 to 11.3 us in each. No version with all the work done is shown to beat the kernel before.

## Why the prediction was wrong

*The start: right.* First score at 157.5 us (161 forecast). 5.2 us of that are not the change's: the first tap of attention began at 115.45 us in this execution and at 120.69 in the one before. From that tap the way is 42.0 us instead of 63.0, 21.0 less (22.7 forecast).

*Group 0: right.* 76.4 us (77.5 forecast), with 3.93 us of waiting for the upper row (4 forecast): slots 0 to 2 took 24.0 us (22.4), the rest 52.4 (55.1).

*"I charge 0.5 us for each of seven groups" for the rows: the first step that failed.* The working had the wait and its cover nearly right, some 5 us of issue and landing against 4.5 us of slot 3, and took the landing of [rows 8], 2.2 us, measured at DMA shares of 0.68 and less. Among the next group's loads it was 6.1 us in group 2, so TensorE waited 4.80 us there and 1.23 to 4.24 in groups 1 and 3 to 7. Each of these seven groups has one long stretch at 0.50, 14 to 24 us; in groups 1 and 5 it began before the wait, behind the diagonal. Rival (c) named this place and mechanism, with 5 us of stall and 4.5 of clock, and its total came within 3 us, which is luck: by e1 its condition, over 4.2 us a group, was met in groups 6 and 7 (7.5 and 13.4 us) and not in group 5 (nothing) nor in 1 to 4 (3.5 in all). I gave it 0.08 because group 6 kept clock 1.00 through short waits [rows 3]; those were under 1 us. That an idle stretch of this length costs the clock is what e3 shows. As to the size: e1 took back 1.0% of the total, 11 us, and 21 us in groups 6 and 7. (c)'s 63 us for the row alone are not borne out.

*"The diagonal ... become two pieces of 16 matmuls, and I charge 0.5 us each": failed.* e13 against e14 shows 25.7 us for six pieces, 4.3 each. The kernel before paid part of that, so it is not all loss; but the gain that the prediction booked on groups 1, 3 and 5 was not there, and in groups 1 and 5 of the changed kernel the clock fell behind the first half. In [rows 9] the clock fell with TensorE busy in all 4.00 us and the diagonal's matmuls running: I wrote the row down and drew only half of it, that a busy share doesn't keep the clock.

*"The wait for loads goes, since low maxima start in slot 3": failed.* In the changed kernel TensorE waited 1.04 us for loads in group 2 and 1.54 in group 4. In group 1 of e1 a head's loads are late by 2.5 us and in that of e12 by 3.0, and in e7, whose low maxima start a slot earlier, TensorE walks behind them in groups without any other burden.

*The taps: right in sign, mis-sized.* Spreading them is worth 14 to 16 us (e2, e8), where the working had most of 22.6. In e12's groups 2 and 4, at clock 0.97 and 1.00, a half costs 4 to 5 us over group 6 (50.8 and 49.8 against 45.7), not 2.5.

*Groups 5 to 7: "3 us more"*, measured 30 more (161.2 against 131.5). e1 explains 21 of it, in groups 6 and 7, by the row. The pace that the prediction took from group 6, 48.0 us, had 2.4 us of group 5 in it.

Not settled: why group 1 takes 63 to 73 us in most kernels of this family, why the kernel before loses so little clock behind its diagonal, and how far single falls are chance. They are in part: groups 3 and 5 have the same program in e1 and e4 and took 54.9 and 57.8 us in the one, 61.4 and 50.0 in the other, and group 2 took 50.8 us in e12 and 65.0 in e13, so one group of one profile proves little. The parts found do not add up one by one, since a wait taken away lets another show.

## What to carry to other kernels

A transfer's landing time read from a stretch with spare DMA time is no price for the same transfer in a full one: before a small row is moved between a producer and a reader, see what the DMA engines do just there, and keep slots between (e1's four were enough). The queue that issues it counts too: work behind four issues waits 2.4 us. A stall on a kernel that lives on the clock must be priced with the half-clock stretch behind it, read from the trace's own stalls and from its trains of small matmuls, even where these count as busy; if work can stand in the stall, the clock may repay it, as in e3. And an order that takes one part of every head first wants every head's loads first.

## What the runs showed of the hardware

- Half clock outlasts its cause: 24 us behind a wait of 2.2 us (group 7 after), 31 behind one of 1.55 (e13, group 2). The Trainium skill (TensorE: Matmul & The Clock Gate, section HAM oscillation — how this bites in real kernels) tells of waits for transfers that throttle the engine anew; the trace agrees, with these numbers. Twenty matmuls in the place of that wait kept the clock at 1.00 (e3, group 7).
- Sixteen matmul records of eight columns, 1.9 us, are followed by half clock in six of six cases in e12, with TensorE busy throughout, in two of five in e11 that began at full clock and in none of two in e4's group 5; with fourteen of the sixteen left out there is no fall in groups 3 and 5 (e13).
- Two maxima folds of 128x16 took 1.16 us and the negation 0.96 beside GpSimd's products (e1, 396.6 us), and 0.41 and 0.17 us with GpSimd idle (changed kernel, 301.6 us). The Trainium skill (SBUF — State Buffer, section Who interferes with whom) says that a VectorE instruction with two inputs in SBUF contends with a GpSimd instruction that reads SBUF; the fold, which has both there, agrees.
- TensorE went on 1.5 us after the issue of the row's four transfers at DMA share 0.12 (group 7) and 6.1 us after it at 1.01 (group 2).
